# Routing of a 32-expert mixture: work moved from VectorE to GpSimd, sums by halves, another order on TensorE, and eleven unread matmuls

**Trace summary.** How to read it: one execution, slowest core, us unless ns; L and a number is a source line. 1 busy time by engine, 2 the same in 40 slices (tenths; PEclk the granted TensorE clock), 3 DMA queues, 4 the chain that set the end, 5 groups by cost and what they waited for, 6 DMA issues and landing times.

```text
span 1165.2 us, 16819 instructions
## 1 busy us (share of the span) xinstructions
PE 1027.0 (88%) x3807; PEld 579.0 (50%) x3809; DVE 503.9 (43%) x1322; ACT 313.4 (27%) x678; POOL 411.5 (35%) x326
## 2 busy tenths in 40 slices
PE   6999999771297999999999999659989999989995
PEld 3555555351143555555555555346545444656663
DVE  5444443679851333333333333246652320435443
ACT  4222222231042232222222222133333212222221
POOL 2000120100002455555564655454170114455653
PEclk9999999885556999999999999969989999999998
DMA  9101111130002667788796877462232023576673
GB/s 301 37 36 36 36 36 45 60 112 1 9 0 81 160 167 195 188 222 208 191 221 168 201 190 198 86 244 109 90 128 91 36 109 141 114 171 148 140 142 49
DMA packets 65468, 142.76 MB, mean 123 GB/s; under 512 B 16279, under 2 KB 16407, under 8 KB 64928
## 3 DMA queue, kind: packets, MB, share of 16 engines
q0 software_dynamic: 25984, 51.56, 23.5%
q1 hardware_dynamic: 38896, 90.36, 22.8%
q10 hardware_dynamic: 560, 0.53, 0.1%
HBM read 105.63 MB, written 47.51 MB: 131 GB/s over the span
## 4 chain that ended last, share of the span: by engine, by line
PE 69%; DMA 13%; DVE 7%; issue 5%; ACT 2%; POOLq 1%; POOL 1%; DVEq 1%; SPq 0%; ACTq 0%
PE bank L1083 15%; PE bank L883 5%; PE bank L848 5%; PE bank L1214 5%; PE bank L1204 5%; PE bank L867 5%; DMA x_d<-XL,si 4%; DMA x_d<-Y,si 4%; PE bank L1034 4%; PE bank L1043 4%; PE bank L911 4%; PE bank L1016 3%; PE bank L1157 3%; PE bank L1175 2%; PE bank L856 2%
## 5 line engine op out<-in xcount | busy, mean ns | idle before, releaser
L1083 PE MATMUL bank<-wbuf,XE 128*128 x640 | 223.0, 492 | 1.7 <-ACT XE L723 1.0
L1083 PEld LDWEIGHTS bank<-wbuf,XE 128*128 128x128 f32 x640 | 116.5, 192 | 67.1 <-issue 4.4
L1593 DVE TENSOR_TENSOR hm<-bank,sg 128x192 f32<-128x192 f32 x80 | 28.6, 357 | 153.0 <-ACT sg L762 153.0
L532 POOL DMA_INDIRECT x_d<-Y,si x40 | 64.1, 1602 | 83.4 <-DMA x_d<-XL,si 29.2
L762 ACT ACTIVATE sg<-bank 128x192 f32<-128x192 f32 x80 | 26.4, 330 | 238.8 <-PE bank L1083 238.7
L532 POOL DMA_INDIRECT x_d<-XL,si x40 | 64.0, 1600 | 64.3 <-DVE Y L1596 18.4
L1043 PE MATMUL bank<-wbuf,hT 128*128 x160 | 82.1, 595 | 0.7 <-issue 0.7
L723 ACT ACTIVATE XE<-bank 128x512 f32<-128x512 f32 x116 | 68.7, 592 | 20.1 <-PE bank L911 11.9
L1083 PE MATMUL bank<-cbuf,XE 128*128 x288 | 69.0, 383 | 2.6 <-ACT XE L723 2.6
L1034 PE MATMUL bank<-cbuf,hT 128*128 x144 | 69.4, 606 | 1.6 <-issue 1.6
L487 POOL TENSOR_TENSOR X<-X,vbg 128x512 f32 x16 | 16.7, 1061 | 150.3 <-DVE XL L1261 143.0
(11 more groups left out here) (246 smaller groups left out, 1679.1 us busy)
## 6 DMA issues: line engine op xcount, KB each, us to landing
wbuf<-w_up SPq DMA_DIRECT2D x32, 768.0 KB, 6.1
cbuf<-w SPq DMA_DIRECT2D x16, 512.0 KB, 4.7
wbuf<-w_down SPq DMA_DIRECT2D x32, 192.0 KB
wbuf<-w_down SPq DMA_DIRECT2D x32, 128.0 KB
x_d<-X SPq DMA_DIRECT2D x8, 512.0 KB, 2.8
rows_d<-XL SPq DMA_DIRECT2D x4, 1024.0 KB, 6.5
cbuf<-ctx_t SPq DMA_DIRECT2D x8, 512.0 KB, 4.1
cbuf<-ctx SPq DMA_DIRECT2D x8, 512.0 KB, 3.4
```

Source lines behind the costliest of these rows:

```text
L532: pool.indirect_dma_start(out=dest, out_offset=bass.IndirectOffsetOnAxis(ap=si[b][:, 0:1], axis=0), in_=Y[b][:], in_offset=None, bounds_ch ...
L1083: mm = pe.matmul(bank[1][:, 0:width], XE[:, c, :], place(wu, e, c), start=(c == 0), stop=(c == KC - 1))
```

**Timings so far.**

| | before |
|---|---|
| median of 3 runs (lowest to highest) | 1171.46 us (1169.29 to 1171.48) |
| the profiled execution | 1166.9 us, span 1165.2 us |
| TensorE busy | 1027.0 us (88%) |
| VectorE busy | 503.9 us (43%) |
| GpSimd busy | 411.5 us (35%) |
| ScalarE busy | 313.4 us (27%) |
| routing, norm to lists | about 228 to 358 us of the span |
| first gather of the experts issued | 359.17 us |

**Reference program.**

```python
x = x + tanh(g_xattn[0]) * L0_xattn(layernorm(x), ctx, ...)
x = x + tanh(g_ffn[0]) * L0_ffn(layernorm(x), ...)      # the routing changed here
x = x + tanh(g_xattn[1]) * L1_xattn(layernorm(x), ctx, mask)
x = x + tanh(g_ffn[1]) * L1_ffn(layernorm(x), ...)

# L0_ffn: 32 experts, top 8 of them, of which the first 4 are "primary"
probs = softmax(x @ gate_weight.T)
top_value, idx = top_k(probs, 8)
weights = top_value / clip(sum(top_value), 1e-12)
prim, sec = idx[:, :4], idx[:, 4:]
sim_cand = sim[sec[:, :, None], prim[:, None, :]]       # sim with ones on its diagonal
best_sim, best_i = max(sim_cand, -1), argmax(sim_cand, -1)
new_sec = where(best_sim < 0.5, sec, prim[best_i])
combine = sum(one_hot([prim, new_sec], 32) * weights[..., None], axis=1)
for e in range(32):
    g, u = split(x @ w_gate_up[e].T)
    y += (silu(g) * u) @ w_down[e].T * combine[:, e]
```

**Modification.** GpSimd makes all sixteen products of the similarities, in three buffers instead of two, and VectorE only sums them. In `dispatch`, GpSimd takes tiles 11 to 15 of the two products with `hot` and of their sums, and VectorE tiles 0 to 10. Sums over the eight choices, and GpSimd's sum over the 32 experts, are additions of one half to the other instead of a reduction. TensorE and ScalarE work in another order: a quarter's folded logits come two tiles into the next quarter, and the similarities of quarters 1 to 3 behind all logits. Six matmuls whose results nobody reads stand ahead of the list loop, and five behind it. The reduction for `vgain`, which the second attention uses, moves behind the first mixture's experts.

```diff
+TD = 11
-        wide4 = [W[:, b].rearrange("p d (a k e) -> p (d a) k e", k=PRIM, e=E0) for b in range(2)]
+        wide4 = [W[:, b].rearrange("p d (a k e) -> p (d a) k e", k=PRIM, e=E0) for b in range(3)]
...
     # GpSimd
+            for q in range(4):
+                ts = slice(4 * q, 4 * q + 4)
+                pool.wait_ge(hot_ok, q + 1)
+                pool.wait_ge(similar_ok, q + 1)
+                for j in range(4):
+                    n = 4 * q + j
+                    if n > 2:
+                        pool.wait_ge(cand_ok, n - 2)
+                    pool.tensor_tensor(wide4[n % 3], primary(simr_sb[q][:, :, j, :]), hot[:, ts, 0:PRIM, :],
+                                       ALU.mult).then_inc(product_ok, 1)
+
+            rest, wr, hr = slice(TD, T), wide[:, TD:T], hot[:, TD:T]
+            n = T - TD
+            pool.wait_ge(fw_ok, 1)
+            pool.wait_ge(rows0_stored, 16 * 4)
+            pool.tensor_tensor(wr, hr, fw[:, rest, :].unsqueeze(3).to_broadcast([P, n, TOPK, E0]), ALU.mult).then_inc(rest_ok, 1)
+            for k, half in enumerate((4, 2)):
+                pool.wait_ge(rest_ok, k + 1)
+                pool.tensor_tensor(wr[:, :, 0:half, :], wr[:, :, 0:half, :], wr[:, :, half:2 * half, :], ALU.add).then_inc(rest_ok, 1)
+            pool.wait_ge(rest_ok, 3)
+            pool.tensor_tensor(comb[:, rest, :], wr[:, :, 0, :], wr[:, :, 1, :], ALU.add).then_inc(rest_ok, 1)
+            pool.wait_ge(rest_ok, 4)
+            pool.wait_ge(gp_ok, 1)
+            pool.tensor_tensor(wr, hr, gp[:, rest, :].unsqueeze(2).to_broadcast([P, n, TOPK, E0]), ALU.mult).then_inc(rest_ok, 1)
+            for k in range(4):
+                half = E0 >> k + 1
+                pool.wait_ge(rest_ok, k + 5)
+                pool.tensor_tensor(wr[:, :, :, 0:half], wr[:, :, :, 0:half], wr[:, :, :, half:2 * half], ALU.add).then_inc(rest_ok, 1)
+            pool.wait_ge(rest_ok, 9)
+            pool.tensor_tensor(slot[:, rest, :], wr[:, :, :, 0], wr[:, :, :, 1], ALU.add).then_inc(rest_ok, 1)
...
     # TensorE (ScalarE's order is changed to match)
                 for q in range(4):
                     for t in range(4 * q, 4 * q + 4):
                         tr(t)
-                    if m == 0 and q > 1:
-                        similarities(q - 2)
-                    if q:
+                        if m == 0 and q and t == 4 * q + 1:
+                            back(q - 1)
+                        if m == 0 and t == 11:
+                            second_choices(0)
+                        if m == 0 and t == 13:
+                            similarities(0)
+                    if m and q:
                         back(q - 1)
                     logits(q)
-                    if m == 0 and q:
-                        second_choices(q - 1)
...
-            similarities(2)
-            second_choices(3)
-            similarities(3)
+            for q in range(1, 4):
+                second_choices(q)
+                similarities(q)
+            def warm(n):
+                for k in range(n):
+                    pe.matmul(bank[3][:], ident[:], X[:, 0, :], start=True, stop=True)
...
             lists_edge(0, G0, True)
+            warm(6)
             with pe.Fori(0, T // 2) as i:
                 lists_pair(0, TOPK, G0, i)
             lists_edge(0, G0, False).then_inc(hots_mm[0], 1)
+            warm(5)
...
     # VectorE
                 for j in range(4):
-                    run(dve.tensor_tensor(wide4[j % 2], third(simr_sb[q][:, :, j, :], PRIM), hot[:, ts, 0:PRIM, :], ALU.mult))
-                    R(dve.tensor_reduce(cand[:, ts, j, :], wide4[j % 2], AX.X, ALU.add))
+                    n = 4 * q + j
+                    dve.wait_ge(product_ok, n + 1)
+                    dve.tensor_reduce(cand[:, ts, j, :], wide4[n % 3], AX.X, ALU.add).then_inc(cand_ok, 1)
...
-                run(dve.tensor_tensor(room, hots, last(f, E), ALU.mult))
-                dve.tensor_reduce(comb[:, :, 0:E], room.rearrange("p t k e -> p t e k"), AX.X,
-                                  ALU.add).then_inc(comb_ok, 1)
+                tn = TD if m == 0 else T
+                own, hown = room[:, 0:tn], hots[:, 0:tn]
+                run(dve.tensor_tensor(own, hown, last(f[:, 0:tn], E), ALU.mult))
+                half = K // 2
+                while half > 1:
+                    run(dve.tensor_tensor(own[:, :, 0:half, :], own[:, :, 0:half, :], own[:, :, half:2 * half, :], ALU.add))
+                    half //= 2
+                dve.tensor_tensor(comb[:, 0:tn, 0:E], own[:, :, 0, :], own[:, :, 1, :], ALU.add).then_inc(comb_ok, 1)
                 dve.wait_ge(comb_ok, m + 1)
+                if m == 0:
+                    dve.wait_ge(rest_ok, 4)
...
-                run(dve.tensor_tensor(room, hots, third(g, K), ALU.mult))
+                run(dve.tensor_tensor(own, hown, third(g[:, 0:tn], K), ALU.mult))
+                s, a = slot[:, :, 0:K], act8[:, :, 0:K]
+                run(dve.tensor_reduce(s[:, 0:tn], own, AX.X, ALU.add))
...
-                run(dve.tensor_reduce(s, room, AX.X, ALU.add))
+                if m == 0:
+                    dve.wait_ge(rest_ok, 10)
```

More of the change, by code:

```diff
@@ L265, in flamingo_kernel @@
         lists_ok = sem("lists_ok")
+        product_ok, cand_ok, fw_ok, gp_ok, rest_ok = (sem(k) for k in "product_ok cand_ok fw_ok gp_ok rest_ok".split())
         gathers_begun, adds_begun, all_stored = (
@@ L351, in _ @@
             sp.wait_ge(comb_ok, 1)
+            sp.wait_ge(rest_ok, 4)
             sp.dma_start(rows0_v[:, :, L:ROW], comb[:]).then_inc(comb_stored, 16)
@@ L505, in _, with primary @@
             pool.tensor_scalar(madd, mmul, 1e30, -1e30, ALU.mult, ALU.add).then_inc(mask_ok, 1)
+            def primary(ap):
+                return ap.unsqueeze(2).to_broadcast([P, 4, PRIM, E0])
+            for q in range(4):
[27 more added lines that the diff above has]
+            pool.tensor_tensor(slot[:, rest, :], wr[:, :, :, 0], wr[:, :, :, 1], ALU.add).then_inc(rest_ok, 1)
             def experts(M, m, width, rows, dest, gmax, before_adds=None, pairs=False):
@@ L680, in evac_logits @@
                 for q in range(4):
-                    if m == 0 and q > 1:
-                        second_choices(q - 2)
+                    if m == 0 and q:
+                        four_logits(q - 1)
                     for t in range(4 * q, 4 * q + 4):
                         tile(t)
+                        if t == 11 and m == 0:
+                            second_choices(0)
+                        if t == 13 and m == 0:
+                            similarities(0)
                     if after:
@@ L687, in evac_logits @@
                         after(q)
-                    elif q:
-                        four_logits(q - 1)
-                    if m == 0 and q > 1:
-                        similarities(q - 2)
                 if not after:
@@ L704, in _ @@
             evac_logits(0, E0, lambda q: XT2[:, q % 2])
-            second_choices(2)
-            similarities(2)
+            for q in (1, 2):
+                second_choices(q)
+                similarities(q)
             act.wait_ge(exp_in, 2)
@@ L1351, in run @@
                 R.wait()
[L1354 to L1357, removed]
             def last(ap, n):
@@ L1394, in similarities @@
                 ts = slice(4 * q, 4 * q + 4)
-                dve.wait_ge(hot_ok, q + 1)
-                dve.wait_ge(similar_ok, q + 1)
                 for j in range(4):
-                    run(dve.tensor_tensor(wide4[j % 2], third(simr_sb[q][:, :, j, :], PRIM), hot[:, ts, 0:PRIM, :], ALU.mult))
-                    R(dve.tensor_reduce(cand[:, ts, j, :], wide4[j % 2], AX.X, ALU.add))
+                    n = 4 * q + j
+                    dve.wait_ge(product_ok, n + 1)
+                    dve.tensor_reduce(cand[:, ts, j, :], wide4[n % 3], AX.X, ALU.add).then_inc(cand_ok, 1)
             def differences0():
@@ L1418, in _ @@
             similarities(3)
-            R.wait()
+            dve.wait_ge(cand_ok, 16)
             dve.wait_ge(rows0_stored, 16 * 4)
@@ L1434, in _ @@
             run(dve.tensor_reduce(left[:], madd4[:].rearrange("p t j i -> p t i j"), AX.X, ALU.add))
-            run(dve.tensor_tensor(fw[:, :, 0:PRIM], fw[:, :, 0:PRIM], left[:], ALU.add))
+            dve.tensor_tensor(fw[:, :, 0:PRIM], fw[:, :, 0:PRIM], left[:], ALU.add).then_inc(fw_ok, 1)
+            dve.wait_ge(fw_ok, 1)
             def dispatch(m, E, K, G, hots, room):
                 f = fw[:, :, 0:K]
-                run(dve.tensor_tensor(room, hots, last(f, E), ALU.mult))
-                dve.tensor_reduce(comb[:, :, 0:E], room.rearrange("p t k e -> p t e k"), AX.X,
-                                  ALU.add).then_inc(comb_ok, 1)
+                tn = TD if m == 0 else T
[6 more added lines that the diff above has]
+                dve.tensor_tensor(comb[:, 0:tn, 0:E], own[:, :, 0, :], own[:, :, 1, :], ALU.add).then_inc(comb_ok, 1)
                 dve.wait_ge(comb_ok, m + 1)
```

(19 more changed lines are left out.)

**Outcome.** The kernel now needs 1.2% less time.

The changed kernel takes 1154.22 us (median of 4 runs, 1152.01 to 1157.83) against 1170.38 us of the kernel before beside it: ratio 0.9875, 95% interval 0.9851 to 0.9899. The profiled execution takes 1152.01 us, its span 1150.3 us, 14.9 us less than before.

A forecast was written before the change was run, and what follows sets the result against it. VectorE was taken to set the order where the change acts, with TensorE waiting except in the quarter loop; gains of 7, 5, 2.5 and 2.5 us sum to 17 us, all on the path: 1155 us, range 1143 to 1163.

The forecast's parts named there:

- the similarities, 7 us: Quarter loop: earlier logits and sixteen products off VectorE end the last reduction near 275 us instead of 282, 7 us gained.
- the combine matrix, 5 us: Dispatch: VectorE's 4.42 and 7.09 us become 3.0 and 2.7, GpSimd's five tiles about 6 us beside it; 5 us gained.
- the slots, 2.5 us: Slots: 4.42 us for the product and as much for its reduction become 6.1 us, GpSimd close behind; 2.5 us gained.
- the five unread matmuls behind the lists, 2.5 us: Wait for first gather: first expert tile at the high clock, 2.84 instead of 5.15 us; about 2.5 us in all.
- the six ahead of the lists, nothing: They end some 6 us before the first list matmul, so nothing expected; if they held the clock, another 8 to 10 us.

**Why the prediction was right in its time and wrong in several of its terms.**

**Main cause.** TensorE's order in the quarter loop is the largest part of the gain, about half of it. Before the change TensorE folded the second quarter's logits only after it had transposed the first quarter's choices, for which it waited on VectorE, and made their similarities. VectorE stood 7.04 us before these logits. TensorE in the kernel before:

```profile
241.40 1.12 PE L963 MATMUL bank<-ident,big 128*128 128x128 f32 x4 [2.22 <-DVE big L1385]
...
245.88 1.53 PE L972 MATMUL bank<-simd,hm 128*128 128x128 f32 x8
247.27 1.08 PE L941 MATMUL bank<-fold,hT 128*128 128x32 f32 x8
```

With the new order the wait is 1.33 us. That order alone, put into the kernel before, brought the second expert tile 6.1 us forward (from 141.87 us to 135.81 us behind the last store of the attention's result), 5.3 us of it by the candidates, and measured 0.9949 of its time. With the whole change the same point comes 10.8 us sooner; with the whole change but the old order, only 3.2 us sooner. With the order, the sums by halves and the unread matmuls, but none of GpSimd's routing work, it comes 11.0 us sooner, as soon as with the whole change.

**Right in size, half right in cause: the similarities, 7 us.** They gained 6.5 us. The prediction put this down to both the earlier logits and the sixteen products taken from VectorE. The order alone gave 5.3 us. With the routing's work taken from GpSimd again the candidates came 1.05 us later, so the products gave no more than that, and the remaining 0.15 us are the moved reduction for `vgain`. The prediction took 1.06 us for a product on GpSimd; four products take it 4.9 us undisturbed, but up to 6.4 us beside VectorE. VectorE's cast of the indices takes up to 1.26 us instead of 0.18 then, its one-hot vectors 2.2 instead of 1.2 us, and it waits 7.7 us for products. With the old order the moved products made the candidates 0.9 us later than before the change.

**Wrong: the combine matrix, 5 us.** It gained 1.1 us (11.58 to 10.49 us). The step that failed is that GpSimd would do its five tiles, in about 6 us, beside VectorE's eleven: its instructions for them last from 281.56 to 291.91 us, as the two engines hardly work beside each other here. (The prediction's own figures, 2,400 outputs at 2.07 ns, make 5.0 us and not 6.) GpSimd's product took 5.25 us, of which 2.20 us fell after VectorE's product had ended, and each halving on either engine ended one halving's length after the other engine's. With all 16 tiles on VectorE the matrix took 8.77 us: the halvings alone gain 2.8 us, and sharing gave 1.7 us of it back. The Trainium skill, in "SBUF — State Buffer", section "Who interferes with whom", says that a VectorE instruction with two inputs in SBUF and a GpSimd instruction that reads SBUF use one shared read interface, so that the later one waits for the whole of the earlier one. By that rule a shared sum of products takes the sum of both engines' times, and the trace agrees for the halvings: VectorE's first was issued at 284.64 us, GpSimd's product ended at 286.81 us, the halving at 288.29 us. GpSimd's product itself ended sooner than the rule would have it: 2.20 us behind VectorE's, where 1.23 us for 512 outputs, its undisturbed time in the similarities, would make about 3.1 us for 1,280 (an estimate). The same section says that a `tensor_reduce` doesn't contend on this chip, and the candidates' reductions do stay at 0.69 us beside GpSimd's products.

**Wrong: the slots, 2.5 us.** They gained 0.3 us (10.88 to 10.55 us). The step that failed is that GpSimd would follow close behind VectorE and cost it next to nothing. VectorE's own two passes came out as forecast, 6.2 us instead of 8.84. But GpSimd's product took 5.74 us and ended 2.76 us after VectorE's, and VectorE waited 0.81 us for GpSimd's last sum. The small table instructions beside GpSimd's halvings grew as well, one of them from 0.32 us to 1.05 us, and all together from 1.2 to 2.8 us. So 2.3 us of the 2.7 were lost again.

**Right in kind, too large: the five unread matmuls behind the lists, 2.5 us.** Against the kernel before, 2.2 us were gained from the first gather's issue to the second tile (10.9 to 8.65 us). With all eleven left out of the changed kernel the same stretch took 10.05 us, so the five are worth 1.4 us by this run. The first tile's eight matmuls took 2.84 us with them, but without them not always the 5.15 us of the kernel before: 4.35 us in that run, and 4.50 us with the new order alone. The clock rose sooner within the first tile there, although neither run has anything in that place that the kernel before lacks.

**Right: the six ahead of the lists, nothing.** They ended 9.3 us before the first list matmul, not 6, the clock had fallen again (0.50 in the last 2.0 us), and the loop took 37.85 us.

**Not forecast.** From the combine matrix to the groups' places the changed kernel took 4.61 us instead of 5.25, since the clock rose within TensorE's counts. It rose there without the unread matmuls too (4.4 us), but not with GpSimd's five tiles back on VectorE (5.25 us), so this gain is not shown to be the change's.

**The sum.** Forecast were 17 us on the path; 10.8 us are found there: 6.5 + 1.1 + 0.6 + 0.3 + 2.2, rounded. That the forecast time, 1155 us, is within a microsecond of the measured 1154.22 us is luck: 7.5 us of the forecast, for the combine matrix and the slots, came to 1.4 us, and in the profiles 4.9 us that nobody forecast appeared behind the second expert tile. A second profile of the unchanged kernel had 791.1 us there instead of 795.2, so these us are mostly variation between executions. The changed kernel without any of GpSimd's routing work, which reaches the second tile at the same time (130.91 against 131.08 us), measured 0.9903 (0.9872 to 0.9934), 11.25 us faster than the kernel before beside it. The change is therefore worth about 11 us by the path. The changed kernel itself was not timed again, so how much of its 0.9875 belongs to it beyond that stays open.

**What to carry to other kernels.**

When an engine in the middle of a loop waits, look first at the program order of the engine it waits for: here a step that nobody needed yet stood ahead of the one that was awaited, and reordering alone gave more than all the work moved off the waiting engine. Before elementwise work with two operands is shared between VectorE and GpSimd, price it as if the two ran one after the other, unless the trace shows them running together; here halvings on VectorE alone made the combine matrix 1.7 us faster than the shared version, and the first gather came 0.7 us sooner. And sum the path from a point ahead of the change to a point behind it: a total that agrees with the forecast may hold two errors.

**What the runs showed of the hardware.**

- VectorE and GpSimd took turns at the halvings: each ended about one undisturbed length after the other engine's instruction (1.48, 1.39 and 0.74 us for 1,408, 640 and 704 outputs). Even an instruction on one partition (1x161) grew from 0.32 to 1.05 us beside a GpSimd pass. Reductions of one input, 0.69 us beside the products and 3.09 us for 2,816 values (4.42 us for 4,096 before), did not grow.
- GpSimd by itself needs 1.23 us for a product of 512 outputs (4.92 us for four), VectorE 0.68 us. The Trainium skill, in "GPSIMD Engine Reference", section "4.1 Engine selection", gives VectorE for elementwise work and calls GpSimd about twice as slow with two inputs; these rows agree, with 1.8 times.
- TensorE's records are busy through all 37.9 us of the list loop, of fp16 matmuls, and yet the granted clock stays at 0.50 (1.2 GHz). It rose during the five unread fp32 matmuls that follow: their weight loads took 0.34 us up to 352.68 us and 0.19 us from 354.05 us.
- In four profiles without unread matmuls the first expert tile's eight matmuls took 5.15, 5.10, 4.50 and 4.35 us, against 2.84 us at the high clock, two of them of the unchanged kernel (5.15 and 5.10 us).
- The time behind the second expert tile varied from 790.2 to 795.2 us over eight profiles, two of the unchanged kernel among them with 791.1 and 795.2 us.
